# A fused attention and feed-forward kernel: the vector engine's shift moved to GpSimd, and each head's matmuls put in blocks

**Trace summary.** How to read it: one execution, slowest core, us unless ns; L and a number is a source line. 1 busy time by engine, 2 the same in 40 slices (tenths; PEclk the granted TensorE clock), 3 DMA queues, 4 the chain that set the end, 5 groups by cost and what they waited for, 6 DMA issues and landing times. The chain is left out here.

```text
span 1675.1 us, 28747 instructions
## 1 busy us (share of the span) xinstructions
PE 1272.4 (76%) x8222; PEld 947.0 (57%) x8223; DVE 997.7 (60%) x1949; ACT 554.4 (33%) x928; POOL 698.3 (42%) x614
## 2 busy tenths in 40 slices
PE   0566557888888888977577677869999999999500
PEld 0556456777777777754344455546666666666300
DVE  1569668888889888733354455624444444444355
ACT  2233324333344333221022232214444445445200
POOL 1568566666677766600165500012222222222276
PEclk9778778999999999998799999989999999999855
DMA  3133433444443444331144434312222222222399
GB/s 94 49 93 105 118 95 105 125 122 132 127 130 119 119 119 119 108 101 38 60 80 117 107 105 128 111 51 88 80 82 86 79 86 84 79 88 82 119 376 345
DMA packets 96887, 186.35 MB, mean 111 GB/s; under 512 B 13308, under 2 KB 21700, under 8 KB 96836
## 3 DMA queue, kind: packets, MB, share of 16 engines
q1 hardware_dynamic: 82724, 145.65, 28.9%
q0 software_dynamic: 14112, 40.06, 7.6%
HBM read 124.54 MB, written 61.12 MB: 111 GB/s over the span
## 5 line engine op out<-in xcount | busy, mean ns | idle before, releaser
L1267 PE MATMUL e_ps_gu<-gu_hi,e_xT 128*128 x1152 | 282.3, 314 | 0.0
L818 PE MATMUL a_ps_y<-a_kv_hi,a_toep_hi 128*128 128x288 f32 x640 | 215.7, 337 | 80.6 <-issue 46.7
L818 PE MATMUL a_ps_y<-a_kv_lo,a_toep_hi 128*128 128x288 f32 x640 | 202.5, 316 | 0.0
L818 PE MATMUL a_ps_y<-a_kv_hi,a_toep_lo 128*128 128x288 f32 x640 | 201.7, 315 | 0.0
L754 POOL TENSOR_TENSOR a_halves<-a_prods 128x512 f32<-128x512 f32 x128 | 178.5, 1405 | 51.1 <-DVE a_prods L1026 36.4
L818 PEld LDWEIGHTS a_ps_y<-a_kv_hi,a_toep_hi 128*128 128x128 f32 x640 | 134.5, 210 | 92.1 <-issue 75.1
L1267 PE MATMUL e_ps_gu<-gu_lo,e_xT 128*128 x576 | 180.6, 314 | 0.0
L742 POOL TENSOR_TENSOR a_kv_lo<-a_kv,a_kv_hi 128x2304 fp32r<-128x2304 f32 x32 | 170.7, 5336 | 12.3 <-ACT a_kv_hi L901 12.3
L1242 POOL COPY e_row_at<-slot_row 128x1 uint32 x72 | 26.9, 374 | 310.1 <-PE e_ps_x L1259 283.5
L1359 DVE SCALAR_TENSOR_TENSOR e_hid<-e_ps_gu,scales,e_gated 128x352 f32<-128x352 f32 x72 | 42.0, 583 | 172.3 <-PE e_ps_gu L1267 172.3
L1267 PEld LDWEIGHTS e_ps_gu<-gu_hi,e_xT 128*128 128x128 f16 x1152 | 113.1, 98 | 52.9 <-issue 0.4
(11 more groups left out here) (199 smaller groups left out, 3035.7 us busy)
## 6 DMA issues: line engine op xcount, KB each, us to landing
y_sorted<-e_y SPq DMA_DIRECT2D x72, 256.0 KB, 2.0
a_x_in<-in_x SPq DMA_DIRECT2D x32, 256.0 KB, 5.4
a_c_in<-in_ctx SPq DMA_DIRECT2D x32, 256.0 KB, 5.4
a_toep_hi<-kpad SPq DMA_DIRECT2D x32, 256.0 KB, 4.4
a_toep_lo<-kpad SPq DMA_DIRECT2D x32, 256.0 KB, 5.5
a_x_again<-in_x SPq DMA_DIRECT2D x32, 256.0 KB, 4.2
x_rows<-a_x SPq DMA_DIRECT2D x32, 256.0 KB, 2.2
xn_rows<-a_xn SPq DMA_DIRECT2D x32, 256.0 KB, 5.1
```

Of the source, the lines that this page charges most:

```text
L818: mm = pe.matmul(out, w[:, u, t], m[:, u, r, :].rearrange("p b n -> p (b n)"), start=(ib == 0 and k == 0), stop=(ib == lb and k == 2))
L1267: mm = pe.matmul(out, xT[:, u, a, kb, :], b[:, bass.ds(e, 1), kb, k * F:(k + 1) * F].rearrange("p a f -> p (a f)"), start=(kb == 0 and n = ...
```

**Old kernel.**

| | us |
|---|---|
| median of 3 runs (1669.92 to 1672.22) | 1670.67 |
| the profiled execution's own time | 1676.83 |
| its span | 1675.1 |
| PE, DVE busy over the span | 1272.4, 997.7 |
| POOL, ACT busy over the span | 698.3, 554.4 |

**Reference program.**

```python
# x, ctx: (16, 256, 512) f32; here 32 heads, 8 channels to a head, 16 rows of the batch
def xattn(k, v, q, ssm_kernel, D):                    # k = v = ctx, q = layernorm(x)
    kv  = einsum('bhil,bhjl->bijhl', k, v)            # products of all pairs of channels
    y   = causal_convolution(kv, ssm_kernel)          # along the 512 positions, one kernel per head
    out = einsum('bijhl,bhil->bjhl', y + kv * D, q)
    return out
x = x + xattn(ctx, ctx, layernorm(x), ssm_kernel, D)
def moe(h):                                           # 4096 tokens of 512
    top_w, top_i = top_k(softmax(h @ gate_w), 2)      # 8 experts, 2 chosen
    routed = sum over the 2 of top_w * (silu(h @ w_gate[e]) * (h @ w_up[e])) @ w_down[e]
    shared = (silu(h @ sw_gate) * (h @ sw_up)) @ sw_down
    return routed + shared
x = x + moe(layernorm(x))
```

**Patch.** The lists of all engines in `fused` get another order, and their lags differ. TensorE runs the four convolution blocks of a head directly after one another, then the logits and the four turns, then the gate, up, turn and down of the half tile. ACT's list has the rounding of `kv` and the other activations ahead of the half tile's, and the reversal and copy of the context behind `extend_q`. The shift (minus mean times rstd) is computed by POOL, with `tensor_scalar`, behind rstd. `products` reads its first operand from the turned context in PSUM (`ps_in`), where it read `kext`; the turn of q then waits for `kv_done`. The shared tiles run 8 steps behind the heads (12 before). The shared weights are split one piece a step in two slots, where it was one every second step in one. The router's steps come after the loop, where they stood within its last steps. The loop's first 5 pairs of steps are unrolled (7 before).

```diff
-        PIECES = {1: 0, 3: 1, 5: 2, 7: 3, 9: 4, 11: 5}
+        PIECES = {n: n for n in range(6)}
...
-        split = SplitPieces(..., piece_at, "a_w_", plain_down=True)
+        split = SplitPieces(..., piece_at, "a_w_", slots=2, plain_down=True)
...
 # SyncE
-            run_skewed(sp, H, [(LAG, load_rows), (0, load_x), (LAG + 1, store_tile), (6, store_xn), (0, load_c), (2, load_again),
-                               (LAG - 1, load_tile), (6, store_xT), (4, store_x2), (0, load_kernel)], peeled=7)
+            run_skewed(sp, H, [(6, store_x2), (7, store_xn), (8, store_xT), (LAG + 2, store_tile), (0, load_c), (3, load_again),
+                               (LAG + 1, load_rows), (0, load_x), (LAG, load_tile), (1, load_kernel)], peeled=5)
...
 # GpSimd, in rstd_of
+                    pool.wait_ge(rstd_done, n)
+                    pass_waits(pool, s)
+                    pool.tensor_scalar(shift[:, which, u, :], moments[:, which, u, 0:1], rstd[:, which, u, :], -1.0,
+                                       ALU.mult, ALU.mult).then_inc(shift_done, 1)
...
-                                 (0, rstd_of(0, q_moments, q_eps, q_rstd)), (2, add_halves((0,))), (1, low),
-                                 (2, add_halves((1, 2, 3))), (4, rstd_of(1, n_moments, n_eps, n_rstd))], peeled=7)
+                                 (2, add_halves((0,))), (1, low), (2, add_halves((1,))),
+                                 (4, rstd_of(1, n_moments, n_eps, n_rstd, n_shift)), (2, add_halves((2, 3))),
+                                 (0, rstd_of(0, q_moments, q_eps, q_rstd, q_shift))], peeled=5)
 # TensorE
 turn_c:
-                pe.wait_ge(qext_done, n)
-                pe.wait_ge(logits_kept, n)
+                pe.wait_ge(qext_done, n + 1)
 turn_q:
-                if isinstance(pair, int) and n == H:
-                    pe.wait_ge(qext_done, n + 1)
-                    pe.wait_ge(logits_kept, n + 1)
-                else:
-                    pe.wait_ge(kext_done, n + 1 + 2)
+                pe.wait_ge(kv_done, n + 2)
+                pe.wait_ge(logits_kept, n)
 route_logits:
-                pe.wait_ge(qext_done, min(n + 6, H) + 2 if isinstance(pair, int) else n + 8)
-                pe.wait_ge(logits_kept, n + 7)
+                pe.wait_ge(kv_done, min(n + 6, H) + 2 if isinstance(pair, int) else n + 8)
+                pe.wait_ge(qext_done, min(n + 5, H) + 2 if isinstance(pair, int) else n + 7)
+                pe.wait_ge(logits_kept, n + 5)
...
-            run_skewed(pe, H, [(2, convolve((0,))), tiles(pe, gate), tiles(pe, shared.up), (2, convolve((1,))), (6, turn_normed),
-                               (2, convolve((2,))), (0, turn_c), tiles(pe, shared.turn_h), (2, convolve((3,))), (1, turn_q),
-                               tiles(pe, shared.down), (3, turn_sums), (7, route_logits),
-                               at_step(H + 10, lambda: router.count(pe))], peeled=7)
+            run_skewed(pe, H, [(2, convolve((0, 1, 2, 3))), (7, route_logits), (6, turn_normed), (3, turn_sums), (1, turn_q),
+                               (0, turn_c), tiles(pe, gate), tiles(pe, shared.up), tiles(pe, shared.turn_h),
+                               tiles(pe, shared.down)], peeled=5)
+            router.count(pe)
 # ScalarE
-            run_skewed(act, H, [tiles(act, shared.swish), (1, norm_q), (0, backwards), (6, high_turned), (1, high), (0, extend_k),
-                                tiles(act, shared.high), (1, extend_q), (0, squares), (5, norm_x2), at_step(3, gate_high),
-                                beside(act, split.high), at_step(H + 8, lambda: router.exponents(act))], peeled=7)
+            run_skewed(act, H, [(1, squares), (1, norm_q), (6, high_turned), (1, high), (5, norm_x2), (1, extend_q),
+                                (0, backwards), (0, extend_k), tiles(act, shared.swish), tiles(act, shared.high),
+                                at_step(3, gate_high), beside(act, split.high)], peeled=5)
+            router.exponents(act)
 # VectorE: shift_of is gone; in products
+                turned = ps_in[:, :].rearrange("p (r j) -> p r j", j=HD)
-                first = bass.AP(ke.tensor, ke.offset, [ke.ap[0], [EXT, ROWS], [0, FULL - 1], [1, HD]])
+                first = bass.AP(turned.tensor, turned.offset, [turned.ap[0], [HD, ROWS], [0, FULL - 1], [1, HD]])
...
-            run_skewed(dve, H, [(1, products), (1, shift_of(0, q_rstd, q_done, q_shift)), (4, add_x), (8, keep_logits),
-                                at_step(H + 9, lambda: router.choose(dve)), at_step(H + 11, lambda: router.place(dve)),
-                                at_step(0, gate_peak), at_step(3, gate_scale), at_step(4, gate_low),
-                                (2, weigh((0,))), (0, read_x), tiles(dve, shared.hidden), (3, add_quarters), (2, weigh((1,))),
-                                beside(dve, split.scale_of), (3, add_last), (5, shift_of(1, n_rstd, xn_done, n_shift)),
-                                (4, read_x2), at_step(H + 8, route), tiles(dve, shared.low), (2, weigh((2,))), (6, low_turned),
-                                (2, weigh((3,))), tiles(dve, shared.result), beside(dve, split.peaks_of),
-                                beside(dve, split.low_of), at_step(H + 10, keep_pairs)], peeled=7)
+            run_skewed(dve, H, [at_step(0, gate_peak), at_step(3, gate_scale), at_step(4, gate_low),
+                                (2, weigh((0,))), (1, products), (4, add_x), (2, weigh((1,))), (3, add_quarters),
+                                beside(dve, split.scale_of), (2, weigh((2,))), (3, add_last), (2, weigh((3,))),
+                                (6, low_turned), (7, keep_logits), (0, read_x), (4, read_x2), tiles(dve, shared.hidden),
+                                tiles(dve, shared.low), tiles(dve, shared.result), beside(dve, split.peaks_of),
+                                beside(dve, split.low_of)], peeled=5)
+            route()
+            router.choose(dve)
+            keep_pairs()
+            router.place(dve)
...
-    s["SHARED_LAG"] = 12
+    s["SHARED_LAG"] = 8
```

More of the change, by code:

```diff
@@ L622, in piece_at @@
             return [] if n is None else [divmod(n, 3)]
-        split = SplitPieces(nc, c, s, shared_sources, shared_parts, shared_scales, piece_at, "a_w_", plain_down=True)
+        split = SplitPieces(nc, c, s, shared_sources, shared_parts, shared_scales, piece_at, "a_w_", slots=2, plain_down=True)
         block = c.enter_context(nc.Block())
@@ L685, in load_tile @@
                 if u == 0 and (not isinstance(pair, int) or pair < s["FUSED_TILES"]):
+                    if isinstance(pair, int) and pair == 0:
+                        sp.wait_ge(xT_stored[0], 32)
                     for v in range(2):
-                        sp.wait_ge(xT_stored[v], 16 * pair + 32)
+                        sp.wait_ge(xT_stored[v], 16 * pair + 16)
+                    pass_waits(sp, s)
                     shared.load_x(sp, pair)
@@ L723, in _, with rstd_of @@
             pool.wait_ge(zeroed, 2)
-            def rstd_of(which, moments_done, eps_done, rstd_done):
+            def rstd_of(which, moments_done, eps_done, rstd_done, shift_done):
                 def stage(pair, u):
@@ L949, in _ @@
             dve.sem_inc(xT_lo_done, 3)
-            dve.sem_inc(logits_kept, 8)
+            dve.sem_inc(logits_kept, 6)
             shared.begin_dve(dve)
@@ L975, in read_x @@
                 statistics(0, x_in[:, u, :], u, no(pair, u), q_stats, q_moments)
[L977 to L985, removed]
             def products(pair, u):
@@ L991, in products @@
                 dve.wait_ge(kv_lo_done, n)
-                ke = kext[:, u, :, :]
-                dve.tensor_tensor(kv[:, :, FULL * HD:NP], ke[:, :, 0:FULL], ke[:, :, FULL:HD], ALU.mult)
-                first = bass.AP(ke.tensor, ke.offset, [ke.ap[0], [EXT, ROWS], [0, FULL - 1], [1, HD]])
+                ke, turned = kext[:, u, :, :], ps_in[:, :].rearrange("p (r j) -> p r j", j=HD)
+                first = bass.AP(turned.tensor, turned.offset, [turned.ap[0], [HD, ROWS], [0, FULL - 1], [1, HD]])
                 second = bass.AP(ke.tensor, ke.offset + 1, [ke.ap[0], [EXT, ROWS], [1, FULL - 1], [1, HD]])
-                dve.tensor_tensor(kv[:, :, HD:FULL * HD].rearrange("p r (d j) -> p r d j", d=FULL - 1), first, second, ALU.mult)\
+                dve.tensor_tensor(kv[:, :, HD:FULL * HD].rearrange("p r (d j) -> p r d j", d=FULL - 1), first, second, ALU.mult)
+                dve.tensor_tensor(kv[:, :, FULL * HD:NP], turned[:, :, 0:FULL], ke[:, :, FULL:HD], ALU.mult)\
                    .then_inc(kv_done, 1)
@@ L1069, in route @@
             def route():
-                dve.wait_ge(logits_kept, H + 8)
+                dve.wait_ge(logits_kept, H + 6)
                 router.subtract_top(dve)
```

**After the run.** New time over old: 1.0956, so slower.

| | before | after |
|---|---|---|
| median, us | 1670.3 (1669.09 to 1672.22) | 1830.62 (1827.6 to 1831.9) |
| ratio to before, 95% interval | | 1.0956 (1.0937 to 1.0975) |
| span of the profiled execution, us | 1675.1 | 1828.6 |
| eighth rounding of kv starts, us | 182.06 | 201.95 |
| last (32nd) rounding of kv starts, us | 685.07 | 855.62 |

The kernel is slower by 9.6%. ScalarE's rounding of kv is done once a head, so its starts in the timeline tell the pace. The 153.5 us between the spans are 19.9 us more up to the eighth head, 150.7 us more in the next 24, and 17.0 us less behind them. So the pace of a head is what there is to explain.

The account below looks back on a forecast made before the run. TensorE's new order, a chain with three holes, was to set the pace at about 25 us a head: 26 steps times 5 us is 130 us more, less perhaps 10 us, giving 1785 us, 8 in 10 within 1725 to 1845.

Parts of the forecast that it names:

- The freed VectorE: VectorE loses the shift, 3.2 us a head, becoming shorter than TensorE; it was not expected to set the pace afterwards.
- The first hole: TensorE's fourth convolution block waits about 2 us for VectorE to weigh the second, behind products and the residual add.
- The second hole: Between TensorE's turns of normed rows and context, ScalarE's work takes about 5 us; two short turns cover 1 us.
- the named list: ScalarE between those turns: convert normed rows, round kv (2.1 us), normalise (0.8), extend q (0.6 plus second part), reverse context (0.6).
- The third hole: In the half tile, hidden, its turn, two conversions and the down projection follow with nothing between: 2.5 us of waiting.
- With some 16 to 17 us of its own work TensorE then needs about 25 us a head: TensorE's total per head in the new order: its own work plus the waits in the three holes.
- The first heads: Six steps ahead of the half tiles keep about 20 us, limited by kv's rounding and low part; gain perhaps 10 us.
- The shorter lag: Shared tiles run closer behind the heads; its effect is paid back by a router that no tile overlaps.
- the half tiles' steps: Half tiles meet the convolution in 26 steps, each 5 us longer: 130 us more.

**Why the prediction was right, and which step of it missed.**

The change was forecast to be slower, 1785 us with a range of 1725 to 1845; it took 1830.6 us, 1.0956 times the time before. The main cause is TensorE's order: a head's convolution, turns and half tile stand in blocks, so that each short dependence on another engine becomes a wait, and TensorE comes out of the second of two waits close together at half clock. Its waits rose from 2.5 to 6.9 us a head, and the lower clock cost 2.5 us a head. Shown: with the gate and up projections put ahead of the turn of the context, and ScalarE's swish with them, the kernel took 1706.6 us (1.0163 of the time before); with the gate put ahead of the turn of the sums besides, 1670.6 us (0.9993); with VectorE weighing the second block first besides, 1660.4 us (0.9909). All other edits stayed in. From there to the 0.9668 of the shift moved alone 2.4% of the time before are left, and their cause stays open.

- The freed VectorE would not set the pace. Right: it was busy 52% of the stretch from 300 to 700 us, and a head took 27.24 us where it had taken 20.96. What the prediction left out is that the shift is worth much by itself: moved alone in the kernel before, it gave 0.9668 of the time. The rest of the change gave that away and 9.6% more.
- The first hole, 2 us of waiting ahead of the fourth block of the convolution: it measured 1.3 us.
- The second hole, between the turn of the normed rows and the turn of the context, 5 us of ScalarE's work less 1 us of turns: it measured 1.5 and 2.15 us in two parts, so the sum was near. ScalarE did work through the named list without a gap, from 500.27 to 504.86 us in one head. But the prediction left out a second path beside it: the turn of the sums shares a PSUM buffer with the normed rows and waits until ScalarE and VectorE have read it, and the turn of q and its extension follow. With the rounding of kv and the normalised rows moved behind the reversal of the context, the longer wait fell by 0.6 us a head only, so most of this work had run beside that path.
- The third hole, 2.5 us of waiting inside the half tile: it measured 0.7 and 1.2 us, 1.9 us together.
- "With some 16 to 17 us of its own work TensorE then needs about 25 us a head": this is the step that missed. The waits were 6.9 us, less than the forecast 8.5 us, but the own work was 20.3 us (27.24 less 6.9).
- The first heads would gain 10 us: they lost 20 us up to the eighth rounding of kv. In that stretch VectorE waits once 11.6 us for the peak of a weight piece, which is now split one a step; this was not isolated.
- The shorter lag would be paid back by the router: from the last rounding of kv to the end it took 17.0 us less. This was not isolated either.

The terms of the sum were 130 us more for the half tiles' steps and 10 us less for the first heads, which makes 1791 us, close to the 1785 us that was forecast. Measured were 150.7 us more in the last 24 heads, 19.9 us more before them and 17.0 us less behind them. That the time lay inside the range was luck in part: without those 17 us, which were not forecast, it would have been about 1848 us, above the range.

**What to carry to other kernels.**

An engine that serves several short dependence chains needs its list interleaved: put between a piece and the piece that waits for its result something independent that is at least as long as the other engines' part. Price a wait of TensorE not by its length alone; look at the granted clock in the rows behind it, and fill it with work that is needed anyway. When one edit frees an engine and another changes the order, measure the first alone: here a gain of 3.3% was hidden under a loss.

**What the runs showed of the hardware.**

A tiny VectorE operation can stand behind GpSimd. In the kernel before, the shift on 128x1 took 0.152 us in the median and up to 5.08 us. Two rows of that kernel's timeline:

```profile
412.79 5.44 POOL L754 TENSOR_TENSOR a_halves<-a_prods 128x512 f32<-128x512 f32 x3
...
417.01 1.23 DVE L983 SCALAR_TENSOR_TENSOR a_shift<-a_moments,a_rstd 128x1 f32<-128x1 f32 x1
```

GpSimd's three sums end at 418.23 us and the shift at 418.24 us. Of the 64 shifts 24 took over 1 us, and each of these ended within 0.03 us of the end of a GpSimd operation. On GpSimd the same shift took 0.26 us in the median. The Trainium skill, Perfetto Trace Analysis, section "Optimizing Scalar/DVE Operations", warns that VectorE and GpSimd share a read port of SBUF and that moving work between the two might not help. The stretched operations agree with the sharing; moving the work did help here, as moving the shift alone gave 0.9668 of the time.

Products' larger part (1536 elements a partition, two operands) took 1.74 to 2.84 us with both operands in SBUF: 2.80 us or more where GpSimd's sums ran beside it and 1.74 or 1.75 us where they did not. With the first operand in PSUM it took 1.74 to 1.75 us in all 32 heads. In the changed kernel that alone does not show that PSUM did it, as GpSimd was idle beside it in each of the last 24 heads. But with kv rounded behind the context, GpSimd's sums ran all through it in several heads, and it took 1.74 to 1.75 us there too.
